# Squares over 1568 numbers, row sums out of the copy, mask products on GpSimd, and new instruction lists for a gated convolution pre-activation

## The chip, the cores and the metric

The kernel runs on the eight cores of one Trainium2 chip. Each core works on 8 of the 64 images, and no core talks to another. The metric is the device time in microseconds of the slowest core. Each core has five engines with lists of their own: TensorE (PE) for matmuls, VectorE (DVE), ScalarE (ACT), GpSimd (POOL), and SyncE (SP), which here only issues the DMAs of the images, the weights and the stores. Engines wait for one another through semaphores.

## The reference

The input is x of 64 images, 256 channels and 56 x 56 = 3136 pixels, with W1 (196 x 3136) and W2 (3136 x 196). What is computed, cut to its core:

```python
g = x.reshape(B, 32, 8, H, W)                  # 32 groups of 8 channels
m, s = mean(g, (2, 3, 4)), var(g, (2, 3, 4))
gn = ((g - m) / sqrt(s + 1e-5)).reshape(x.shape)
y = mean(gn, axis=1).reshape(b, h * w)         # one number for each pixel
y = relu(y @ W1.T)                             # 196 hidden units
y = sigmoid(y @ W2.T)                          # 3136 gates
idx = argsort(abs(y), axis=1)[:, :1568]        # the smaller half
y[rows, idx] = 0.0
out = x + broadcast(y to all 256 channels)
```

So for each image: the variance of each group, a mean over channels weighted by it, two small matrix products, the exact smaller half of the gates set to zero (with ties by index), and one add over the whole image.

## The kernel before

**Tiles.** `xs` holds six images in SBUF; images 6 and 7 reuse the slots of images 0 and 1, each half once the stores of that half have landed. A half image (`CUT` = 1568 pixels for all channels) is one load of 1568 KB. The 3136 pixels are split in 8 pieces of 392 numbers; an "add" takes one piece of both channel planes (784 numbers).

**Stages of an image n.** TensorE sums the channels of a group (`sums`, L331: sixteen matmuls in four parts). ScalarE sums these over the pixels (`sum_rows`, L548 and L551, whose output goes to an unread place) and separately copies them to `group_sums` (`keep_sums`, L572). From the first half's sum comes a pilot mean (`pilot`, `keep_pilot`), and ScalarE squares the image against it, 784 numbers at a time, eight times an image (`square`, L589, with an accumulator). Images 0 and 1 get their variance from VectorE (`half_statistics`, L759) instead. TensorE adds the squares over the groups (`var`), ScalarE takes them out (`variance_of`), GpSimd makes the coefficients (`coefficients`, L684 to L692), and TensorE makes the weighted channel mean of each pixel (`to_pixels`, L381).

**Stages of a pair of images.** Two images together go through the first layer (`first_layer`, L408, 28 matmuls, each of which the trace shows as two), the hidden units and the second layer (`second_layer`, L441), then the sigmoid into `gates` (L626). A search for the 1568th largest gate follows, ten rounds: VectorE counts (`count`, L788, one pass of 392 numbers with a sum, and a one-column xor, L790), TensorE totals over the partitions (`totals`, L449), VectorE narrows the value down (`narrow_down`, L794, L799). The mask comes next (`count_ties` and `mask`, L803 to L823): ties are counted, `larger` marks the gates above the value (L809), the split gates in `masks` are multiplied with "at least the value" (L812), a scan ranks the ties (L820), and two more passes (L822, L823) finish `masks`. TensorE then spreads each piece over the channels (`spread_piece`, L475) into one of three PSUM banks, and the add follows: on VectorE straight from PSUM (L748), or, for the pieces of `ON_POOL`, on GpSimd (L711) from a copy that ScalarE makes (`copy_spread`, L647). GpSimd also splits the gates for the spread's precision (`split`, L701).

**What sets the order.** Each engine runs a list written out by hand, one tuple a task. In TensorE's list `(S, n, a, b)` are sums, `(M, n)` and `(M0, n)` means, `(V, n)` the variance, `(X, n, a, b)` the pixels, `(L1, ...)`, `(H, ...)`, `(L2, ...)` the layers, `(T, pair, k)` the totals, `(SP, pair, a, b)` the spreads, and `(W, k)` k filler matmuls of 128 x 512 that compute nothing that is read (`keep_clock`, L489). In VectorE's list `(C, pair, k)`, `(ND, pair, k)`, `(CT, pair)`, `(MK, pair)` are count, narrow down, ties and mask, `(A, pair, i)` an add. A task that waits holds all behind it on its engine. `STORE_ENDS` cuts each image's stores.

## Time and profile before

| | us |
|---|---|
| median of 3 runs | 203.75 (201.81 to 203.77) |
| the profiled execution | 203.39 |
| its span on core 5, the slowest | 201.6 |
| spans of the other cores | 194.6 to 197.8 |
| mean granted TensorE clock, core 5 / all cores | 0.81 / 0.81 to 0.85 |

The span is from the first to the last instruction of the program on a core. Core 5 is the one that the rows below are of. "Granted clock" is the share of TensorE's full 2.4 GHz that it was given; the other level is 1.2 GHz. Busy times of different engines overlap, so they don't add up to the span. HBM traffic is 30.8 MB read and 25.7 MB written on a core.

### The profile page before, as it was taken

To read this page: it belongs to the slowest core of one execution; us is meant where nothing else is said; L and a number is where in the kernel's file an instruction comes from. 1 tells how busy PE (TensorE), PEld (TensorE's weight loads), DVE (VectorE), ACT (ScalarE), POOL (GpSimd) and SP (SyncE) were. 2 spreads that over 40 slices of the span, in tenths; PEclk is the share of its full clock that TensorE was granted. 3 is DMA by queue.
4 is the path that set the end of the run, shared out by engine and by line. 5 is a ranking of instruction groups with operands and counts; after the bars stand their busy time and mean duration, and the time that the engine had idled before them with its cause. 6 is when DMAs were issued, how large, how long until landed. Compare 5 with 4: busy or idle time off the path is not lost.

```text
span 201.6 us, 3362 instructions; the slowest of 8 cores (194.6 to 201.6 us)
## 1 busy us (share of the span) xinstructions
PE 147.8 (73%) x1251; PEld 62.3 (31%) x1251; DVE 120.0 (60%) x328; ACT 88.7 (44%) x225; POOL 55.8 (28%) x58
## 2 busy tenths in 40 slices
PE   0399899977776899999998999989999501127300
PEld 0133445512221352653535352343543100001000
DVE  0077972002752677942665856995758899889600
ACT  2003030003684898798898866688102620003200
POOL 0000101002100224202202025950206999008920
PEclk9999999696997875999699589987959955555555
DMA  6999999999999999967999999999102784707996
GB/s 149 305 307 324 364 317 250 158 355 338 324 331 334 328 329 347 408 218 179 272 394 297 226 338 356 382 357 353 58 0 106 309 367 178 314 5 278 365 386 248
DMA packets 13177, 56.72 MB, mean 281 GB/s; under 512 B 852, under 2 KB 2388, under 8 KB 13028
## 3 DMA queue, kind: packets, MB, share of 16 engines
q1 hardware_dynamic: 12872, 56.30, 83.5%
q10 hardware_dynamic: 288, 0.19, 0.4%
q8 instruction: 10, 0.16, 0.3%
q14 instruction: 7, 0.06, 0.1%
HBM read 30.80 MB, written 25.69 MB: 280 GB/s over the span
## 4 chain that ended last, share of the span: by engine, by line
PE 36%; DMA 22%; DVE 15%; SPq 9%; ACT 7%; POOL 4%; issue 2%; POOLq 1%; ACTq 0%; DVEq 0%
DMA xs<-x 22%; PE sums_ps L331 7%; PE net_bank L489 6%; PE net_bank L408 6%; SPq L251 5%; ACT marks L589 5%; PE spread_ps L475 5%; PE net_bank L441 5%; DVE marks L788 4%; PE stat_bank L381 4%; DVE small L790 4%; POOL xs L711 4%; DVE xs L748 3%; SPq L281 1%; DVE small L799 1%
## 5 line engine op out<-in xcount | busy, mean ns | idle before, releaser
L489 PE MATMUL net_bank<-count_consts 128*128 128x512 f16 x145 | 44.5, 434 | 9.2 <-DMA count_consts<-count_table 8.6
L589 ACT ACTIVATE marks<-xs,small 128x784 uint8<-128x784 f32 x48 | 45.6, 951 | 1.3
L748 DVE TENSOR_TENSOR xs<-xs,spread_ps 128x784 f32<-128x784 f32 x42 | 38.6, 966 | 9.8 <-PE spread_ps L475 9.7
L788 DVE TENSOR_SCALAR_CACHE_REDUCE marks<-gates,small 128x392 uint8<-128x392 f32 x40 | 24.8, 621 | 24.3 <-ACT gates L626 23.0
L331 PE MATMUL sums_ps<-xs,consts 128*32 128x392 f32 x256 | 29.7, 560 | 5.1 <-DMA xs<-x 5.1
L711 POOL TENSOR_TENSOR xs<-xs,w_sb 128x784 f32<-128x784 f32 x14 | 25.5, 1847 | 11.1 <-ACT w_sb L647 11.1
L475 PE MATMUL spread_ps<-masks,count_consts 128*128 128x392 bf16 x64 | 21.5, 409 | 7.3 <-DVE xs L748 3.8
L759 DVE BATCH_NORM_STATS2 masks<-xs 128x6 f32<-128x392 f32 x32 | 15.4, 554 | 13.8 <-DMA xs<-x 13.8
L711 POOL TENSOR_TENSOR xs<-xs,gate_copy 128x784 f32<-128x784 f32 x8 | 14.9, 1864 | 27.5 <-ACT gate_copy L647 27.5
L489 PEld LDWEIGHTS net_bank<-count_consts 128*128 128x128 f16 x145 | 13.6, 110 | 26.5 <-issue 9.4
L647 ACT COPY w_sb<-spread_ps 128x392 f32<-128x392 f32 x14 | 6.4, 491 | 28.6 <-PE spread_ps L475 28.6
L449 PE MATMUL count_bank<-count_consts,small 128*128 128x16 f16 x40 | 7.4, 186 | 14.7 <-DVE marks L788 14.2
L794 DVE SCALAR_TENSOR_TENSOR small<-count_bank,count_consts 128x16 int32<-128x16 f32 x40 | 6.8, 171 | 18.9 <-PE count_bank L449 18.9
L408 PE MATMUL net_bank<-w_sb,pixels 128*32 128x196 f32 (+1 forms) x224 | 16.8, 465 | 0.1
L684 POOL TENSOR_SCALAR small<-small 128x1 f32<-128x1 f32 x6 | 1.8, 297 | 48.5 <-ACT small L598 48.5
L441 PE MATMUL net_bank<-w_sb,hidden 128*32 128x392 f32 (+1 forms) x128 | 13.7, 518 | 1.9 <-DMA w_sb<-w_rest 1.1
L475 PEld LDWEIGHTS spread_ps<-masks,count_consts 128*128 128x128 bf16 x64 | 5.5, 106 | 27.0 <-DVE xs L748 18.0
L790 DVE TENSOR_TENSOR small<-small,count_consts 128x1 int32<-128x1 int32 x40 | 13.6, 340 | 0.0
L381 PE MATMUL stat_bank<-small,group_sums 128*128 128x4 f32 (+1 forms) x112 | 13.3, 243 | 0.0
L687 POOL TENSOR_TENSOR small<-small,consts 128x1 f32<-128x1 f32 x8 | 4.5, 563 | 30.7 <-ACT small L595 30.2
L381 PEld LDWEIGHTS stat_bank<-small,group_sums 128*128 128x128 f32 (+1 forms) x112 | 12.4, 178 | 0.5
L449 PEld LDWEIGHTS count_bank<-count_consts,small 128*128 128x128 f16 x40 | 4.3, 108 | 25.7 <-DVE marks L788 23.1
(67 smaller groups left out, 138.2 us busy)
## 6 DMA issues: line engine op xcount, KB each, us to landing
xs<-x SPq DMA_DIRECT2D x16, 1568.0 KB, 28.2
out<-xs SPq DMA_DIRECT2D x18, 784.0 KB, 8.9
out<-xs SPq DMA_DIRECT2D x5, 1568.0 KB, 6.1
w_sb<-w SPq DMA_DIRECT2D x1, 2352.0 KB, 30.5
out<-xs SPq DMA_DIRECT2D x5, 392.0 KB, 3.6
w_sb<-w SPq DMA_DIRECT2D x2, 784.0 KB, 36.1
out<-xs SPq DMA_DIRECT2D x1, 1176.0 KB, 6.5
w_sb<-w_rest SPq DMA_DIRECT2D x2, 392.0 KB, 36.4
```

The source lines that it names most:

```text
L331: last = t.matmul(sums_ps[32 * q:32 * q + 32, b, 0:PIECE], channel_to_rows, xs[:, n % SLOTS, t2, lo:lo + PIECE], start=t2 == 0, stop=t2 == 1)
L381: last = t.matmul(pixel_ps[0:m, k * QUARTERS:(k + 1) * QUARTERS], group_sums[:, lo:lo + m], coef, start=False, stop=k == CHUNKS - 1)
L408: last = t.matmul(parts_ps[32 * q:32 * q + 32, :], pixels[0:m, 2 * c:2 * c + 32], w1_sb[0:m, c, :], start=k == 0, stop=k == CHUNKS - 1)
L441: last = t.matmul(net_ps[32 * q:32 * q + 32, :], hidden[0:m, u, window:window + 2 * ROWS], w2_sb[0:m, u, half, q, :], start=c == 0, stop=c ...
L475: t.matmul(spread_ps[j % SPREADS][:, 0:PIECE], wide(terms[:, 2 * c + a:2 * c + a + 1], P), upper(masks[:, pair % 2, :]), start=True, stop= ...
L489: t.matmul(bank[:, :], before, before.unsqueeze(1).to_broadcast([P, 4, P]), start=True, stop=True)
L589: sc.activation(unread, xs[:, n % SLOTS, t2, lo:lo + CUT // 2], ACT.Square, bias=minus_shift[n % 2], accum_out=squares[n % 2][:, j:j + 1]) ...
L711: nc.gpsimd.tensor_tensor(values, values, gate, ALU.add).then_inc(pool_added, 1)
L748: v.tensor_tensor(values, values, gate, ALU.add).then_inc(added, 1)
L759: return v.bn_stats(stats[:, j * 6:j * 6 + 6], xs[:, n % SLOTS, t2, lo:lo + PIECE])
L788: v.tensor_scalar(ties, gates[:], value, None, ALU.is_lt, ALU.add, accum_out=below).then_inc(counted, 1)
L790: v.tensor_tensor(kept[:, ROWS:ROWS + 1], candidate, turn[:, k + 1:k + 2], ALU.bitwise_xor)
```

## The change

- `square`: four squares of 1568 numbers an image instead of eight of 784 (`PARTS` 8 to 4).
- `sum_rows` and `keep_sums` become one instruction for each half image: the copy into `group_sums` also sums its rows. `group_sums` and `row_sums` have two buffers each, so an image doesn't wait for the pixels of the one before.
- The mask: L809 and L812 leave VectorE. GpSimd gets `keep_large`: "at least the value", the product with `masks`, and "larger than the value", behind the end of the search (`value_found`); VectorE waits for them (`kept_made`) behind the scan.
- GpSimd's adds read from three rotating buffers of `gate_copy` instead of one buffer for the first pairs and the dead first-layer weights for the last ones; `dynamic_dma_scratch_size` is set to 4096, and `at_least` is a new tile.
- `ON_POOL`: GpSimd's adds per pair go from 2, 5, 9, 6 to 0, 10, 8, 6.
- `STORE_ENDS`: 38 stores instead of 29, with the loads of images 5, 6 and 7 between them; the first half of image 2 is loaded ahead of the weights.
- All five lists are in another order; the filler matmuls go from 151 to 112.

```diff
-PARTS = 8
+PARTS = 4
-ON_POOL = ((2, 4), (2, 6, 7, 10, 15), (2, 5, 7, 10, 11, 12, 13, 14, 15), (2, 5, 7, 10, 13, 15))
+ON_POOL = ((), (2, 3, 5, 9, 10, 11, 12, 13, 14, 15), (7, 9, 10, 11, 12, 13, 14, 15), (2, 6, 7, 12, 14, 15))
...
-                    if b == 0 and n:
-
-                        pe.wait_ge(sums_kept, n)
+                    if n:
+
+                        pe.wait_ge(rows_summed, 2 * (n - 1) + b + 1)
...
+            def sum_rows(n, h):
 
                 act.wait_ge(sums_made, 2 * n + h + 1)
...
+                if n >= 2:
+
+                    act.wait_ge(pixels_made, n - 1)
+                sc.activation(group_sums[:, n % 2, h * PIECE:(h + 1) * PIECE], sums_ps[:, h, 0:PIECE],
+                              ACT.Copy, accum_out=row_sums[n % 2][:, h:h + 1]).then_inc(rows_summed, 1)
...
-                    lo = h * CUT + s * CUT // 2
-                    sc.activation(unread, xs[:, n % SLOTS, t2, lo:lo + CUT // 2], ACT.Square,
+                    sc.activation(unread, xs[:, n % SLOTS, t2, h * CUT:(h + 1) * CUT], ACT.Square,
                                   bias=minus_shift[n % 2], accum_out=squares[n % 2][:, j:j + 1]).then_inc(squared, 1)
...
+                if pooled >= COPY_BUFFERS:
+
+                    act.wait_ge(pool_added, pooled - COPY_BUFFERS + 1)
...
+            def keep_large(pair):
+                masked = masks[:, pair % 2, :]
+                pool.wait_ge(value_found, pair + 1)
+                nc.gpsimd.tensor_scalar(at_least[:], gates[:], value, None, ALU.is_ge).then_inc(kept_made, 1)
+                pool.wait_ge(rest_made, pair * 2 + 2)
+                pool.wait_ge(kept_made, pair * 3 + 1)
+                nc.gpsimd.tensor_tensor(masked, masked, at_least[:], ALU.mult).then_inc(kept_made, 1)
+                nc.gpsimd.tensor_scalar(larger, gates[:], value, None, ALU.is_gt).then_inc(kept_made, 1)
...
-                v.tensor_scalar(larger, gate, value, None, ALU.is_gt)
-
-                dve.wait_ge(rest_made, pair * 2 + 2)
-                masked_half[0] = mark(v.scalar_tensor_tensor(masked, gate, value, masked, ALU.is_ge, ALU.mult))
...
                 step(v.tensor_tensor_scan(ranks[:], ties, ties, rank[:, 1:2], ALU.add, ALU.max))
-                wait_for(masked_half[0])
+                dve.wait_ge(kept_made, pair * 3 + 3)
```

GpSimd's list from the last coefficients (image 7) to its end, before; L711 are adds, L701 the splits of pair 3:

```order
L684 TENSOR_SCALAR small<-small 128x1
L687 TENSOR_TENSOR small<-small,consts 128x1
L692 TENSOR_TENSOR small<-consts,small 128x4
L711 TENSOR_TENSOR xs<-xs,gate_copy 128x2x392
L711 TENSOR_TENSOR xs<-xs,w_sb 128x2x392 x3
L701 TENSOR_TENSOR masks<-gates,narrow 128x392
L711 TENSOR_TENSOR xs<-xs,w_sb 128x2x392
L701 TENSOR_TENSOR masks<-masks,narrow 128x392
L711 TENSOR_TENSOR xs<-xs,w_sb 128x2x392 x10
```

The same place in GpSimd's list of the change, from behind the coefficients of image 7; L697 are the adds, L687 the splits, L703 to L707 are `keep_large` of pair 2 and then of pair 3:

```order
L697 TENSOR_TENSOR xs<-xs,gate_copy 128x2x392 x2
L703 TENSOR_SCALAR at_least<-gates,small 128x392
L706 TENSOR_TENSOR masks<-masks,at_least 128x392
L707 TENSOR_SCALAR marks<-gates,small 128x392
L697 TENSOR_TENSOR xs<-xs,gate_copy 128x2x392 x8
L687 TENSOR_TENSOR masks<-gates,narrow 128x392
L697 TENSOR_TENSOR xs<-xs,gate_copy 128x2x392 x2
L687 TENSOR_TENSOR masks<-masks,narrow 128x392
L697 TENSOR_TENSOR xs<-xs,gate_copy 128x2x392
L703 TENSOR_SCALAR at_least<-gates,small 128x392
L706 TENSOR_TENSOR masks<-masks,at_least 128x392
L707 TENSOR_SCALAR marks<-gates,small 128x392
```

Before, pair 1's adds are over when pair 2's mask is made. Now the last four of them, and then pair 2's own, stand directly behind pair 2's products, and one add of pair 2 (the first of a final x7 that follows these rows) stands behind pair 3's.

TensorE's list at the end of search 2 of the change; L439 are totals, L371 the pixels of image 7, L398 the first layer of pair 3, L442 the last total, of the ties, L465 spreads:

```order
L439 MATMUL count_bank<-count_consts,small 128x16
L371 MATMUL stat_bank<-small,group_sums 128x4 x5
L439 MATMUL count_bank<-count_consts,small 128x16
L398 MATMUL net_bank<-w_sb,pixels 32x196 x8
L442 MATMUL count_bank<-small,count_consts 128x1
L398 MATMUL net_bank<-w_sb,pixels 32x196 x16
L465 MATMUL spread_ps<-masks,count_consts 128x392 x2
L398 MATMUL net_bank<-w_sb,pixels 32x196 x4
L465 MATMUL spread_ps<-masks,count_consts 128x392 x2
```

And the same place before, where L449, L381, L408, L452 and L475 are the same tasks and L489 the filler:

```order
L449 MATMUL count_bank<-count_consts,small 128x16
L381 MATMUL stat_bank<-small,group_sums 128x4 x4
L489 MATMUL net_bank<-count_consts 128x512 x2
L452 MATMUL count_bank<-small,count_consts 128x1
L408 MATMUL net_bank<-w_sb,pixels 32x196 x28
L475 MATMUL spread_ps<-masks,count_consts 128x392 x3
```

Before, all 28 matmuls of the first layer stood behind filler and the search's last total. Now eight of them are ahead of that total, and the last four are behind the mask's first spreads.

## Rows read from the trace of the kernel before

**Rows 1.** The page's first part: busy us, share of the span, instructions of each engine.
```profile
PE 147.8 (73%) x1251; PEld 62.3 (31%) x1251; DVE 120.0 (60%) x328; ACT 88.7 (44%) x225; POOL 55.8 (28%) x58
```

**Rows 2.** Busy times in stretches of core 5, cut at VectorE's milestones: start:end, length, engines.
```profile
core 5: us, PE busy (x) PEld busy (x) DVE busy (x) ACT busy (x) POOL busy (x), PEclk, DMA share, GB/s
47.90:68.60 20.70, 16.05 (x138) 6.05 (x137) 10.48 (x52) 13.08 (x32) 1.87 (x2) 0.88 0.99 321
...
72.70:94.00 21.30, 20.89 (x242) 8.59 (x240) 12.87 (x17) 18.51 (x52) 4.76 (x5) 0.84 0.85 295
94.00:111.40 17.40, 16.66 (x144) 8.40 (x144) 11.21 (x52) 14.74 (x38) 3.92 (x8) 0.89 1.00 308
...
116.30:125.70 9.40, 9.38 (x105) 3.53 (x100) 5.53 (x7) 5.64 (x17) 3.84 (x3) 0.92 0.97 349
125.70:144.90 19.20, 17.82 (x143) 8.33 (x135) 15.44 (x56) 12.89 (x32) 9.37 (x11) 0.91 0.85 308
...
149.10:158.05 8.95, 8.79 (x76) 3.11 (x68) 5.62 (x7) 2.50 (x7) 4.74 (x3) 0.84 0.37 142
158.05:175.80 17.75, 2.82 (x14) 1.27 (x14) 16.44 (x52) 3.42 (x8) 13.41 (x9) 0.62 0.67 276
...
180.00:201.60 21.60, 7.04 (x16) 1.41 (x16) 8.99 (x10) 2.92 (x6) 10.89 (x6) 0.50 0.82 298
```

**Rows 3.** The chain that ended last, in order of time: start, us, what.
```profile
8.44 2.55 SPq L281
11.04 2.93 SPq L251
...
18.76 43.57 DMA xs<-x
```

**Rows 4.** DMA issues alone in 9:10.9 and 11.2:13.5: count, size, us to landing.
```profile
w_sb<-w SPq DMA_DIRECT2D x1, 784.0 KB, 37.4
...
xs<-x SPq DMA_DIRECT2D x1, 1568.0 KB, 38.6
```

**Rows 5.** Timeline in search 3, first GpSimd, then VectorE: start, us, what.
```profile
164.24 7.22 POOL L711 TENSOR_TENSOR xs<-xs,w_sb 128x784 f32<-128x784 f32 x4
...
164.30 1.80 DVE L790 TENSOR_TENSOR small<-small,count_consts 128x1 int32<-128x1 int32 x1
...
172.35 0.15 DVE L790 TENSOR_TENSOR small<-small,count_consts 128x1 int32<-128x1 int32 x1
...
173.69 0.15 DVE L790 TENSOR_TENSOR small<-small,count_consts 128x1 int32<-128x1 int32 x1
```

**Rows 6.** Groups by line: shapes, count, busy us, mean ns, idle before and its releaser.
```profile
L589 ACT ACTIVATE marks<-xs,small 128x784 uint8<-128x784 f32 x48 | 45.6, 951 | 1.3
...
L748 DVE TENSOR_TENSOR xs<-xs,spread_ps 128x784 f32<-128x784 f32 x42 | 38.6, 966 | 9.8 <-PE spread_ps L475 9.7
...
L572 ACT COPY group_sums<-sums_ps 128x784 f32<-128x784 f32 x8 | 6.4, 806 | 0.3 <-PE stat_bank L381 0.3
...
L551 ACT ACTIVATE marks<-sums_ps 128x392 uint8<-128x392 f32 x12 | 6.0, 498 | 7.3 <-PE sums_ps L331 6.8
```

**Rows 7.** The same view: the two mask steps, and GpSimd's nearest instructions.
```profile
L701 POOL TENSOR_TENSOR masks<-masks,narrow 128x392 f32<-128x392 f32 x4 | 3.7, 937 | 1.9 <-ACT narrow L634 1.9
...
L812 DVE SCALAR_TENSOR_TENSOR masks<-gates,small,masks 128x392 f32<-128x392 f32 x4 | 2.5, 621 | 0.0
...
L684 POOL TENSOR_SCALAR small<-small 128x1 f32<-128x1 f32 x6 | 1.8, 297 | 48.5 <-ACT small L598 48.5
...
L809 DVE TENSOR_SCALAR marks<-gates,small 128x392 uint8<-128x392 f32 x4 | 1.7, 415 | 0.0
```

**Rows 8.** TensorE's timeline, two first layers; from the chain, six filler matmuls.
```profile
146.18 4.95 PE L408 MATMUL net_bank<-w_sb,pixels 16*32 16x196 f32 x56
...
86.59 1.87 PE L408 MATMUL net_bank<-w_sb,pixels 128*32 128x196 f32 x40
...
140.12 1.31 PE net_bank L489 x6
```

325 lines of the change are left out of this document (158 added, 167 removed).

## The prediction

> **What bounds the kernel now.** I read the page's busy times first: TensorE 73% of the span, VectorE 60%, ScalarE 44%, GpSimd 28% [rows 1]. No engine is full, so work taken off one of them is not time by itself. Then I cut core 5's span at the milestones of VectorE's list, because that list runs pair by pair: search, mask, adds, next search. The searches take 20.7, 17.4, 19.2 and 17.75 us; the stretches from a mask to the next search 21.3, 9.4 and 8.95; the last adds and stores 21.6 [rows 2]. What lies between these rows are the four masks, 4.1, 4.9, 4.2 and 4.2, and 47.9 us come before the first search. Together they are the span, and the change is costed against them. In every stretch up to 144.9 the DMA engines are busy for 0.85 or more [rows 2]; behind it a chain of waits through VectorE, TensorE and ScalarE sets the time, and at the end the stores.
>
> **Start.** The first half of image 2 now goes ahead of the weights. Before, the last weight piece was issued at 8.44 and the half at 11.04 [rows 3]; they took 37.4 and 38.6 us [rows 4] and landed at 45.8 and 49.6. The two change places among the same bytes, so the last weight lands at about 49.6: **+3.8**, since pair 0's gate waits for it.
>
> **Search 0.** TensorE works its list in order. In both kernels a sum of image 3 stands between two totals of the search and waits for a landing at 18.76 + 43.57 = 62.3 [rows 3]. Before, it stood behind the seventh total; now behind the fifth, so more rounds are left after the stall but less time is lost in it. A free round is 173.69 - 172.35 = 1.34 us [rows 5]. From 62.3 I count 1.4 for its eight matmuls and 6.2 for the totals left, 69.9; with its start at 51.7 the search lasts 18.2 instead of 20.7: **-2.5**.
>
> **From mask 0 to search 1.** All sixteen adds of pair 0 go to VectorE, three of them into search 1. Thirteen at 38.6 / 42 = 0.92 us [rows 6] are 12.0, the lower bound; the upper one is the old 21.3. TensorE was busy for 20.89 of it at a granted clock of 0.84 [rows 2]; the same work at the full level is 0.84 x 20.9 = 17.5, and three spreads and a part of image 2's pixels leave the stretch. ScalarE no longer holds it back: a square of 784 numbers takes 0.951, one of 1568 an estimated 1.6, because 392 numbers more cost 0.806 - 0.498 = 0.31 in the rows that differ in size alone [rows 6]. That is 0.3 less for each pair of squares, and as many accumulator reads go. I take 17.7, near TensorE's work: **-3.6**. ScalarE's 88.7 us [rows 1] fall to about 70, but only such pieces reach the chain.
>
> **Search 1, mask 1, search 2.** Three adds inside search 1 cost about 0.5 each beyond the wait for the total. A sum of image 6 stands in front of total 6; I put its landing at 104 to 105, about 3 us after its turn. Less filler returns some of that: 19.7, **+2.3**. Mask 1 is **-0.5**. Image 7 lands some 6 us earlier by the finer interleaving of stores and loads; I cost that at nothing, as pair 2's search covers it. Pair 2's first layer began behind the last total of search 1 and held up the spreads beyond the mask; now most of it is done before that total, so the stretch to search 2 goes from 9.4 to 7.0: **-2.4**. Search 2 loses its five VectorE adds and 28 of its 33 filler matmuls, and runs beside GpSimd's adds as before: 16.8 for 19.2, **-2.4**.
>
> **The mask products.** L809 and L812, 0.415 and 0.621, leave VectorE [rows 7]: 1.04 us of 4.2. GpSimd takes three instructions, and the trace has no tensor_scalar of this size there. Lower bound: its form on one column, 0.297. Upper: the tensor_tensor on the same 392 columns, 0.937 [rows 7]. I take 0.45 for a comparison, which reads one such input instead of two, and 0.94 for the product: 1.85. Beside VectorE's own steps that would leave a mask of 3.5 us. But the trace shows the two engines excluding each other. The xor on one column (L790) takes 0.15 while GpSimd is idle. Beside queued adds it takes 1.80: it starts at 164.30, just behind the first of four adds that begin at 164.24 and take 7.22, and it lasts as long as that add does; the adds follow one another without a gap [rows 5]. The xor reads two SBUF operands, and so do L806, L820, L822 and L823 in the mask.
>
> The Trainium skill (SBUF — State Buffer, section SBUF: two separate sides) states an exclusive lock between a VectorE op with two SBUF inputs and a GpSimd op, held for a whole instruction. By that rule the move to GpSimd works against itself; the xor rows agree with it.
>
> Counted in turns, masks 0 and 1 take 4.4: the products hold L806 back to 1.7 us, and the scan then runs from 2.2 to 3.2. **+0.3** for mask 0. In pair 2 the order shows eight adds right behind the products, four of them with copies already made, and an add of 1.85 slips in ahead of two or three of VectorE's last steps: 8.0 to 9.8. I take 8.9, **+4.7**. In pair 3 one add stands there: 6.2, **+2.0**.
>
> **To search 3, and search 3.** Before, TensorE began pair 3's first layer behind the last total and at the low clock, 4.95 us from 146.18, so to 2 us beyond mask 2 [rows 8]; now two sevenths lie ahead of that total and only the last seventh behind the first spread, and seven adds at 0.92 and 0.4 us in front give 6.8 for 8.95: **-2.15**. In search 3 eight adds and two splits of GpSimd lie beside the ten rounds, some starting late because their spread stands behind a total in TensorE's list, and VectorE has an add of its own inside: 18.5 to 20.5, I take 19.5 for 17.75, **+1.75**. The 24 filler matmuls in it take 1.31 / 6 = 0.22 us each at the high level [rows 8] and fit into the rounds; at twice that, the seven before the last total cost up to 1.9.
>
> **The end.** 6.4 MB of stores fill 21.6 us at 298 GB/s [rows 2]. GpSimd has six adds as before. Two 1568 KB stores come last instead of five smaller ones, but the queue is full of older ones by then: **-0.1**, at most +2.
>
> **Sum:** 3.8 - 2.5 + 0.3 - 3.6 + 2.3 - 0.5 - 2.4 - 2.4 + 4.7 - 2.15 + 1.75 + 2.0 - 0.1 = +1.2. The profiled span of 201.6 becomes 202.8, and with the 1.8 us around it (203.39 against 201.6) the time 204.6. That execution lies 0.4 below the median of 203.75, so this is +0.4%: **no change that can be measured** (a measurement of this kernel tells about 1%).
>
> **Rivals.**
> Faster: the port's turns fall otherwise. VectorE's short gaps between mask steps may let it keep the port, or GpSimd's adds may not be ready. Then masks 2 and 3 cost 4.4 and search 3 its old 17.75: 4.5 + 1.8 + 1.75 = 8.0 less, about 196.6. For it: the sum is 5 us ahead by the end of search 2. Against it: in the xor rows the next add always starts at once. It decides if mask 2 takes under 6 us.
> Slower: TensorE's clock. The granted clock is 0.89 in search 1 and 0.91 in search 2 [rows 2], with 24 and 33 filler matmuls; now 3 and 5 are left. A first layer takes 4.95 us for its 56 rows of matmuls at the low level and 1.87 / 40 x 56 = 2.6 at the high one [rows 8]. Search 1 has 16.66 of TensorE busy, less 24 x 0.22 of filler, plus this layer, 14 us in 19.7; at the low level it would exceed it. This decides if the clock between mask 0 and mask 2 falls under 0.75: +5, about 209.6. For it: search 3 has almost no filler and the end none, and they are at 0.62 and 0.50 [rows 2].
> ScalarE counts for more: if the gates of pairs 2 and 3 wait for squares too, 2 us each, 200.6.
>
> **Chances.** My sum 0.40, covering 201.5 to 207; faster by the port or by ScalarE 0.35, 195 to 201; slower by the clock 0.25, 206 to 211. Of the sum's share 0.03 lies below the 1% line at 201.7 and 0.10 above the other at 205.8. So faster 0.38, within 1% 0.27, slower 0.35. The range leaves out about a tenth at each side: 196 to 209.
>
> **What would show it.** Right: the first count at 51 to 52; search 1 ending near 111 and search 2 near 140; mask 2 at 8 to 9.8 us, its scan or the two steps behind it stretched to 1.5 us and more; mask 3 near 6; ScalarE busy near 70. Wrong: products on GpSimd over 0.95 us; mask steps at their old lengths beside running adds; a first count at 48; a granted clock far off 0.85; more than 23 us from the last mask to the end.

## The result and the profile after

The changed kernel takes **228.4 us** (median of 4 runs, 227.2 to 229.4) against 202.8 us (201.4 to 203.8) for the kernel before on the same chip: ratio **1.123 [1.108, 1.138]**, slower by 12%. I had predicted 204.6 with a range of 196 to 209. The profiled execution took 227.89 us; its slowest core is core 0 with a span of 226.1. Some executions of any of these kernels run slower than the rest, and a ratio compares the others alone; of e2 only one of four, at 219.35 us, was such, so it has none.

First the page's busy times, which answer to [rows 1], and two of its rows of 40 equal slices of the span (each digit the granted clock or the DMA engines' busy share, in tenths):

```profile
PE 163.1 (72%) x1232; PEld 68.7 (30%) x1232; DVE 124.6 (55%) x318; ACT 75.0 (33%) x175; POOL 75.5 (33%) x72
...
PEclk9999575899955579995555859695555555579785
DMA  5999999999999729999958658483048644227995
```

ScalarE did get its work taken away (88.7 to 75.0, I had said about 70). But TensorE's busy time rose by 15 us with 19 fewer matmuls: 19 of the 40 slices show its low level (5, which is 1.2 GHz), for 11 before, 8 of those at the end:

```profile
PEclk9999999696997875999699589987959955555555
```

And the DMA engines, full until 145 us before, have gaps from 80 us on.

The windows of core 0, cut as in [rows 2] at VectorE's milestones: search 0, adds 0, search 1, the stretch to search 2, search 2, mask 2, the stretch to search 3, search 3, the end.

```profile
core 0: us, PE busy (x) PEld busy (x) DVE busy (x) ACT busy (x) POOL busy (x), PEclk, DMA share, GB/s
53.80:72.80 19.00, 15.62 (x110) 6.23 (x111) 10.48 (x52) 11.44 (x23) 2.92 (x5) 0.70 0.97 312
77.90:97.70 19.80, 18.84 (x235) 9.02 (x230) 12.24 (x14) 11.26 (x32) 2.12 (x6) 0.90 0.73 209
97.70:124.30 26.60, 19.64 (x162) 10.10 (x166) 13.60 (x54) 14.49 (x31) 2.91 (x5) 0.59 0.85 280
130.00:140.40 10.40, 10.24 (x76) 4.36 (x76) 5.93 (x9) 4.84 (x14) 4.74 (x5) 0.69 0.66 216
140.40:157.20 16.80, 12.10 (x94) 6.61 (x98) 13.98 (x51) 8.82 (x21) 10.13 (x9) 0.79 0.57 222
157.20:166.00 8.80, 4.82 (x50) 1.79 (x42) 6.72 (x9) 1.01 (x3) 8.57 (x6) 0.50 0.27 102
166.00:177.30 11.30, 11.10 (x53) 2.65 (x53) 6.58 (x8) 1.50 (x4) 4.90 (x3) 0.50 0.75 284
177.30:196.80 19.50, 12.44 (x37) 3.38 (x38) 17.42 (x53) 3.85 (x8) 13.10 (x9) 0.50 0.39 155
203.30:226.10 22.80, 10.16 (x37) 3.62 (x37) 9.02 (x11) 2.82 (x6) 10.98 (x6) 0.75 0.83 300
```

One core is a shaky base, since cores differ by over 10 us in one stretch (search 1 of the changed kernel takes 17.3 to 28.7). So from here on I compare means over the eight cores of a profiled execution, each stretch cut at the same milestones (first count, tie count and end of mask of each pair). "To 1" is the stretch from mask 0 to search 1. The executions were made on several chips, and a part that no edit touches moves too: the changed kernel, e2, e3, e5 and e13 have the same lists up to the first count, and it comes at 54.6, 53.3, 54.5, 53.7 and 52.9. So a difference in the start of under 2 us says little.

| | start | s0 | m0 | to 1 | s1 | m1 | to 2 | s2 | m2 | to 3 | s3 | m3 | end | sum |
|---|---|---|---|---|---|---|---|---|---|---|---|---|---|---|
| before | 47.2 | 18.0 | 4.2 | 22.1 | 17.0 | 4.4 | 9.0 | 18.7 | 4.1 | 7.5 | 17.8 | 4.1 | 22.3 | 196.5 |
| after | 54.6 | 16.0 | 5.3 | 20.8 | 24.6 | 5.7 | 9.7 | 16.1 | 8.8 | 11.3 | 19.4 | 6.6 | 22.9 | 221.7 |
| new operations, old order | 47.3 | 18.2 | 4.2 | 21.2 | 17.0 | 4.4 | 8.8 | 18.8 | 4.1 | 7.3 | 17.8 | 4.1 | 22.5 | 195.5 |
| the same + products | 46.9 | 18.5 | 7.5 | 21.4 | 16.8 | 5.6 | 8.5 | 18.4 | 5.6 | 6.9 | 17.8 | 5.5 | 22.3 | 201.6 |
| loads (e1) | 67.6 | 13.9 | 5.6 | 21.2 | 19.1 | 5.7 | 10.1 | 15.9 | 8.8 | 11.3 | 19.4 | 6.6 | 22.8 | 227.8 |
| adds held (e5) | 53.7 | 15.4 | 5.4 | 21.5 | 25.2 | 5.7 | 9.6 | 16.2 | 5.7 | 12.2 | 19.3 | 5.1 | 24.8 | 219.9 |
| start, filler, load (e9) | 47.6 | 22.7 | 5.7 | 22.1 | 20.4 | 5.7 | 10.5 | 16.4 | 8.8 | 11.3 | 19.4 | 6.6 | 22.0 | 219.2 |
| first layers back (e13) | 52.9 | 16.7 | 5.3 | 21.0 | 23.6 | 5.5 | 8.7 | 15.8 | 8.6 | 10.2 | 19.2 | 6.6 | 23.3 | 217.4 |
| all put back (e14) | 46.6 | 22.2 | 4.4 | 19.6 | 19.5 | 4.1 | 10.6 | 15.9 | 4.1 | 8.8 | 18.7 | 5.1 | 24.1 | 203.8 |
| search 0 spread (e18) | 46.5 | 14.4 | 4.1 | 28.1 | 16.9 | 4.3 | 9.4 | 18.7 | 4.1 | 7.1 | 17.8 | 4.1 | 22.1 | 197.6 |

So of the 25 us: start +7.4, search 1 +7.6, mask 2 +4.7, to search 3 +3.8, mask 3 +2.5, search 3 +1.6, the other masks and the end +3.0, search 0, search 2 and the adds of pair 0 -5.9, to search 2 +0.7. Three suspects stand in the trace.

**Late loads.** TensorE's waits in search 1 (timeline, sums only), and the piece of the chain of waits before the last of them:

```profile
98.07 0.87 PE L322 MATMUL sums_ps<-xs,consts 128*32 128x392 f32 x8 [0.55 <-DMA xs<-x]
...
108.11 1.54 PE L322 MATMUL sums_ps<-xs,consts 128*32 128x392 f32 x8 [3.91 <-DMA xs<-x]
...
113.79 1.54 PE L322 MATMUL sums_ps<-xs,consts 128*32 128x392 f32 x8 [1.96 <-DMA xs<-x]
```

```profile
89.36 14.04 DMA out<-xs
103.42 10.32 DMA xs<-x
```

Image 6's second half is issued only when the store has landed, at 103.4, and lands at 113.7. Cores of the same execution show what such waits are worth. Search 1 on core 2, where the halves landed 5 to 8 us earlier, and what TensorE waited for DMAs in it on core 0 and then on core 2 (in total, times, longest):

```profile
98.60:115.90 17.30, 15.66 (x162) 8.11 (x158) 12.97 (x55) 14.24 (x31) 2.91 (x5) 0.81 0.85 262
```

```profile
PE sums_ps L322 <- DMA xs<-x: 6.4, 3, 3.9
```

```profile
PE sums_ps L322 <- DMA xs<-x: 0.5, 1, 0.5
```

With 0.5 us of these waits search 1 takes 17.3, with 6.4 it takes 26.6; the mean of the eight cores is 5.3. Before, one core waited 0.6 there and the others not at all. The rest of the difference goes with the granted clock, 0.81 on core 2 and 0.59 on core 0.

**GpSimd beside VectorE.** Mask 2 in the timeline, GpSimd and VectorE:

```profile
157.28 1.29 POOL L703 TENSOR_SCALAR at_least<-gates,small 128x392 f32<-128x392 f32 x1 [2.11 <-DVE small L794]
...
158.72 1.02 POOL L706 TENSOR_TENSOR masks<-masks,at_least 128x392 f32<-128x392 f32 x1
...
159.71 1.93 POOL L707 TENSOR_SCALAR marks<-gates,small 128x392 uint8<-128x392 f32 x1
161.61 6.07 POOL L697 TENSOR_TENSOR xs<-xs,gate_copy 128x784 f32<-128x784 f32 x3
161.74 2.12 DVE L818 SCALAR_TENSOR_TENSOR marks<-ranks,marks 128x392 uint8<-128x392 int16 x1 [1.18 <-POOL marks L707]
...
163.90 2.08 DVE L819 TENSOR_TENSOR masks<-masks,marks 128x392 f32<-128x392 f32 x1
```

VectorE's last two mask steps take 2.12 and 2.08 us beside adds of 6.07 / 3 = 2.02, for 0.57 each before.

**TensorE's clock.** TensorE idles for 4.02 us in that mask and does the second layer behind it at the low level, 1.54 us for eight matmuls:

```profile
166.04 0.51 PE L465 MATMUL spread_ps<-masks,count_consts 128*128 128x392 bf16 x1 [4.02 <-DVE masks L819]
...
171.03 1.54 PE L431 MATMUL net_bank<-w_sb,hidden 68*32 68x392 f32 x8
```

This idle time did not bring the level down on this core. The level had fallen at 153.4, inside search 2, which has 5 filler matmuls for 33; the windows on both sides of that:

```profile
146.60:153.40 6.80, 3.89 (x45) 2.10 (x44) 5.89 (x21) 3.87 (x12) 4.24 (x6) 1.00 0.75 298
153.40:157.20 3.80, 2.55 (x16) 2.46 (x20) 3.06 (x13) 0.43 (x2) 1.77 (x1) 0.51 0.21 84
```

On five of the eight cores it fell in search 2 and stayed low through the mask; on all eight the stretch to search 3 has 0.50 or 0.51.

### The profile page after: what moved, and what is told of

The parts are those of the page before. It is cut to its first block, busy times and chain, and to the rows that moved or that the text cites. A ratio compares the mean times of both kernels' runs of the same rounds, so it can differ in the third digit from the quotient of the medians.

```text
span 226.1 us, 3301 instructions; the slowest of 8 cores (215.3 to 226.1 us)
## 1 busy us (share of the span) xinstructions
PE 163.1 (72%) x1232; PEld 68.7 (30%) x1232; DVE 124.6 (55%) x318; ACT 75.0 (33%) x175; POOL 75.5 (33%) x72
## 4 chain that ended last, share of the span: by engine, by line
PE 32%; DMA 30%; DVE 18%; SPq 8%; POOL 5%; issue 1%; POOLq 1%; ACT 1%; DVEq 0%; ACTq 0%
DMA xs<-x 23%; PE sums_ps L322 8%; DMA out<-xs 6%; PE spread_ps L465 5%; PE net_bank L479 5%; PE net_bank L431 4%; PE stat_bank L371 4%; DVE marks L783 4%; DVE xs L743 4%; DVE small L785 4%; SPq L240 3%; DVE marks L818 2%; PE net_bank L398 2%; SPq L269 2%; SPq L267 2%; POOL marks L707 2%
## 5 line engine op out<-in xcount | busy, mean ns | idle before, releaser
L479 PE MATMUL net_bank<-count_consts 128*128 128x512 f16 x104 | 41.8, 515 | 12.2 <-DMA count_consts<-count_table 11.3
L697 POOL TENSOR_TENSOR xs<-xs,gate_copy 128x784 f32<-128x784 f32 x24 | 44.5, 1869 | 15.2 <-ACT gate_copy L634 15.2
L322 PE MATMUL sums_ps<-xs,consts 128*32 128x392 f32 x256 | 39.5, 710 | 9.3 <-DMA xs<-x 9.3
L743 DVE TENSOR_TENSOR xs<-xs,spread_ps 128x784 f32<-128x784 f32 x40 | 37.3, 967 | 14.5 <-PE spread_ps L465 14.2
L573 ACT ACTIVATE marks<-xs,small 128x1568 uint8<-128x1568 f32 x24 | 38.4, 1601 | 0.6
L783 DVE TENSOR_SCALAR_CACHE_REDUCE marks<-gates,small 128x392 uint8<-128x392 f32 x40 | 24.8, 621 | 23.5 <-ACT gates L615 22.3
L465 PE MATMUL spread_ps<-masks,count_consts 128*128 128x392 bf16 x64 | 25.2, 429 | 10.7 <-DVE masks L819 8.5
L634 ACT COPY gate_copy<-spread_ps 128x392 f32<-128x392 f32 x24 | 11.3, 487 | 42.9 <-PE spread_ps L465 37.0
L754 DVE BATCH_NORM_STATS2 masks<-xs 128x6 f32<-128x392 f32 x32 | 15.4, 554 | 14.5 <-DMA xs<-x 14.5
L371 PEld LDWEIGHTS stat_bank<-small,group_sums 128*128 128x128 f32 (+1 forms) x112 | 19.0, 237 | 5.5 <-issue 4.4
L670 POOL TENSOR_SCALAR small<-small 128x1 f32<-128x1 f32 x6 | 1.8, 306 | 54.6 <-ACT small L584 54.6
L789 DVE SCALAR_TENSOR_TENSOR small<-count_bank,count_consts 128x16 int32<-128x16 f32 x40 | 6.9, 172 | 23.8 <-PE count_bank L439 23.6
L542 ACT ACTIVATE group_sums<-sums_ps 128x392 f32<-128x392 f32 x16 | 7.9, 497 | 34.8 <-PE sums_ps L322 34.8
L371 PE MATMUL stat_bank<-small,group_sums 128*128 128x4 f32 (+1 forms) x112 | 19.4, 281 | 0.0
L439 PE MATMUL count_bank<-count_consts,small 128*128 128x16 f16 x40 | 7.7, 192 | 13.1 <-DVE marks L783 12.8
L785 DVE TENSOR_TENSOR small<-small,count_consts 128x1 int32<-128x1 int32 x40 | 17.0, 425 | 0.0
L398 PE MATMUL net_bank<-w_sb,pixels 128*32 128x196 f32 (+1 forms) x224 | 16.5, 427 | 0.5 <-ACT pixels L595 0.5
L431 PE MATMUL net_bank<-w_sb,hidden 128*32 128x392 f32 (+1 forms) x128 | 16.2, 613 | 0.3 <-ACT hidden L607 0.3
L465 PEld LDWEIGHTS spread_ps<-masks,count_consts 128*128 128x128 bf16 x64 | 6.5, 113 | 32.6 <-DVE xs L743 12.7
L439 PEld LDWEIGHTS count_bank<-count_consts,small 128*128 128x128 f16 x40 | 4.7, 118 | 31.4 <-DVE marks L783 27.8
## 6 DMA issues: line engine op xcount, KB each, us to landing
xs<-x SPq DMA_DIRECT2D x16, 1568.0 KB, 22.1
```

The source lines that it names most:

```text
L322: last = t.matmul(sums_ps[32 * q:32 * q + 32, b, 0:PIECE], channel_to_rows, xs[:, n % SLOTS, t2, lo:lo + PIECE], start=t2 == 0, stop=t2 == 1)
L371: last = t.matmul(pixel_ps[0:m, k * QUARTERS:(k + 1) * QUARTERS], group_sums[:, n % 2, lo:lo + m], coef, start=False, stop=k == CHUNKS - 1)
L398: last = t.matmul(parts_ps[32 * q:32 * q + 32, :], pixels[0:m, 2 * c:2 * c + 32], w1_sb[0:m, c, :], start=k == 0, stop=k == CHUNKS - 1)
L431: last = t.matmul(net_ps[32 * q:32 * q + 32, :], hidden[0:m, u, window:window + 2 * ROWS], w2_sb[0:m, u, half, q, :], start=c == 0, stop=c ...
L465: t.matmul(spread_ps[j % SPREADS][:, 0:PIECE], wide(terms[:, 2 * c + a:2 * c + a + 1], P), upper(masks[:, pair % 2, :]), start=True, stop= ...
L479: t.matmul(bank[:, :], before, before.unsqueeze(1).to_broadcast([P, 4, P]), start=True, stop=True)
```

## The experiments

Each edit is made to the kernel named. Ratios are to the kernel before, run on the same chip.

### One suspect at a time

**e1, loads.** The changed kernel with

```diff
-(L, 1, 1), (L, 2, 0), (W1,), (WE,), ... (L, 5, 0), (S, 0, 0, 1), (S, 0, 1, 4), (L, 5, 1)
+(L, 1, 1), (W1,), (WE,), ... (L, 2, 0), ... (L, 5, 0), (L, 5, 1), (S, 0, 0, 1), (S, 0, 1, 4)
```

> The changed kernel with two transfers of SP's list put back: the second half of image 5 is issued ahead of image 0's first two stores (it stood behind them, was issued at 84.12 and landed at 98.02), and the first half of image 2 behind the weights. Load theory: TensorE takes its list in order, so the sums of images 5 and 6 that wait for late halves (stalls of 3.91 and 1.96 us inside search 1) hold up the totals behind them. Then the second half of image 5 lands near 84 to 88, both halves of image 6 by about 105 and those of image 7 by about 127, search 1 falls from 26.6 to about 20 on core 0, the first count starts 2 to 3 us earlier, and the time falls from 228.4 to about 219. Clock theory (TensorE at its low level in search 1): the loads land earlier, but search 1 keeps 24 us or more, and the time stays over 224. Port theory (GpSimd's products and adds against VectorE): masks 5.1, 5.7, 8.8, 6.6 as in the changed kernel.

Measured: 233.9 us, ratio 1.156 [1.145, 1.168], slower still. Search 1 did what I said (24.6 to 19.1), though it began 11.6 us later, at 108.3 for 96.7. But TensorE's new list has image 2's sums ahead of pair 0's network, so it stood there until the half landed:

```profile
50.12 1.53 PE L322 MATMUL sums_ps<-xs,consts 128*32 128x392 f32 x8 [8.53 <-DMA xs<-x]
```

and did that network at the low level; the first count came at 67.6. Two lists have to be moved together.

This run also shows what the clock is worth in search 1. On cores 1 and 4 TensorE waits 0.8 us for image halves there, and the windows of it are:

```profile
105.80:124.50 18.70, 17.00 (x162) 8.33 (x158) 12.96 (x54) 13.58 (x30) 2.90 (x5) 0.70 0.77 255
```

```profile
105.60:121.10 15.50, 13.39 (x166) 7.39 (x162) 12.85 (x54) 13.31 (x31) 2.91 (x5) 0.97 0.88 288
```

18.7 us at a granted clock of 0.70, 15.5 at 0.97. The second is less than the 17.0 before: with the halves in time and the high level, the new list's search 1 is not slow.

**e2, products back on VectorE.** `(KL, p)` leaves GpSimd's list, and VectorE's mask has its two steps again.

> The changed kernel with the mask products back on VectorE (is_gt before, is_ge times mask behind the inverted rest, as in the kernel before); all lists otherwise as changed. Port theory: GpSimd's three steps (1.28 + 1.02 + 1.60 = 3.9 us) both come after VectorE's own steps and shut it out, and in pairs 2 and 3 the adds behind them do too. Then masks 0 and 1 go from 5.1 and 5.7 to 4.2 to 4.9, and masks 2 and 3 from 8.8 and 6.6 to values that tell what the adds alone cost: near 4.4 if the products were all of it, 7 to 8 and 5 to 6 if the adds behind them are. The time falls by 3 to 8 us, to 220 to 225. Clock and load theories: search 1 and the stretches to search 2 and 3 stay at 26, 10 and 11 us, and the time falls by no more than the mask steps do.

Measured: 219.35 us in the one execution that can be compared (1.09 of the kernel before, without an interval), 225.1 to 226.2 in the three others. Of what the products cost here it tells little; the lengths of the masks are steadier. In the profiled execution (225.3 us) masks 0 and 1 went from 5.3 and 5.7 to 4.6 and 4.3, but masks 2 and 3 from 8.8 and 6.6 only to 8.7 and 6.5. In those two the queued adds alone cost as much, whoever makes the products.

**e3, filler.** `(W, 3)` behind ten totals of searches 1 and 2 each, `(W, 8)` ahead of the first spreads of pairs 1 and 2.

> The changed kernel with filler matmuls added to TensorE's list: 3 behind each of the first ten totals of searches 1 and 2 (60 in all) and 8 ahead of the first spread of pairs 1 and 2. Clock theory: TensorE was at the low level (1.2 GHz) for 102 to 126 and 129 to 136 us because it had been idle in between, and sums, spreads and first layers take 1.54 us there for 0.87 at the high one. With the filler the granted clock of 82 to 150 us goes from about 0.7 to 0.9, search 1 falls by 4 to 6 us, the stretches to search 2 and to search 3 by 2 to 4 each, and the time to 215 to 220. Load theory: search 1 still ends on the halves of images 5 and 6 (landing 98, 108, 114), so it keeps 25 us or more; the filler is work in the way, and the time is 228 to 232. Port theory: masks unchanged.

Measured: 224.7 us, 1.115 [1.109, 1.122]. Search 1 kept 25.8 with a granted clock of 0.74 to 0.93 there, for 0.51 to 0.81. So the clock alone does not make its length: the waits for late halves stayed (2.4 to 6.2 us by core), and the filler is work too. The stretch to search 3 split by core, a small experiment of its own. Same instructions, core 0 and then core 2:

```profile
163.10:174.40 11.30, 11.10 (x53) 2.64 (x53) 6.62 (x9) 1.50 (x4) 4.90 (x3) 0.50 0.76 282
```

```profile
158.90:167.10 8.20, 7.85 (x53) 2.41 (x53) 6.62 (x9) 1.49 (x4) 4.25 (x3) 0.79 0.68 256
```

At a granted clock of 0.50 it takes 11.3 us, at 0.79 8.2: the level is worth 3.1 us there. With filler in search 2 every core kept the high level up to 157.9 us or later, to the last part of mask 2, and fell there or just behind it, in or behind 4.3 us without work; three cores came back within 3.5 us, five did not before search 3.

**e4, all three.**

> The three edits before at once: loads, products and filler. If each cause is a part of its own, the gains add: 228.4 less about 9, 4 to 8 and 8 gives 203 to 208, near the kernel before. If they cover each other (TensorE is idle, and so at the low level, because the loads are late), two of them alone give what all give, and the filler adds little to the loads.

Measured: 232.0 us, 1.151 [1.145, 1.157]: the start of e1 again (67.0), with search 1 at 18.8. The gains don't add up, as e1 brings its own loss.

**e5, adds held.** GpSimd's list gets a wait for the finished mask behind `(KL, 2)` and `(KL, 3)`:

```diff
+                pool.wait_ge(masked_made, pair + 1)
```

> The changed kernel with GpSimd's adds behind the products of pairs 2 and 3 held until VectorE has finished that pair's mask (GpSimd waits for the finished mask; the products themselves stay where they are). Port theory: VectorE's last two mask steps took 2.12 and 2.08 us beside queued adds instead of 0.57 each, and waited for the products; with the adds held, mask 2 becomes like mask 1, 5.1 to 5.7 instead of 8.8, and mask 3 5.1 to 5.7 instead of 6.6. TensorE then idles 3 us less before the first spread of pair 2. If it keeps its high level through this, the stretch to search 3 goes from 11.3 to 8.2 as well, as on those cores of the filler run that were at the high level there; the held adds come 3 us later relative to the mask and lie in search 3. Time 221 to 226. Rival: the mask's length is VectorE's own, or the products': mask 2 stays at 7 us or more, and the adds only come later: 228 to 232.

Measured: 225.5 us, 1.122 [1.115, 1.129]. Mask 2 in the timeline of core 0:

```profile
160.41 0.57 DVE L821 SCALAR_TENSOR_TENSOR marks<-ranks,marks 128x392 uint8<-128x392 int16 x1 [1.18 <-POOL marks L707]
...
161.01 0.57 DVE L822 TENSOR_TENSOR masks<-masks,marks 128x392 f32<-128x392 f32 x1
```

2.12 and 2.08 us became 0.57 and 0.57: that GpSimd's adds stretched them is shown for these two steps. Masks 2 and 3 lost 4.6 us together, and 2.8 came back behind them (to search 3 +0.9, end +1.9); that the held adds, which are still to be done, are the reason is likely and not shown. The ratio did not move by what can be measured.

### The start: a square of four

**e6, start.** The changed kernel with `(L, 2, 0)` behind the weights and image 2's sums, pilot and squares behind pair 0's gate, on all three lists.

> The changed kernel with the start put back on three lists: the first half of image 2 behind the weights on SP's list, its sums and pilot on TensorE's list between the first totals of search 0, and its row sums and squares on ScalarE's behind pair 0's split. The run that moved the loads alone had its first count at 64 to 69 us, because TensorE stood at image 2's sums until 50.1 and then did pair 0's network at its low level. Order theory: with the sums behind the gate too, the first count comes back to 46.5 to 48 us (kernel before: 46.5 to 47.9), 6 to 8 us earlier than in the changed kernel, while search 0 is up to 3 us longer as before. The time falls by 3 to 6 us, to 222 to 225, unless the later loads give it all back (rival: search 1 waits for images 5 and 6 all the same and ends where it did, 228).

Measured: 228.2 us, 1.135 [1.126, 1.145]; first count at 53.2, not 47. The weights landed at 45.3, but TensorE was slow.

**e9, old filler at the start too,** and the second half of image 5 ahead of the stores. (Ahead of the first total stand 32 filler matmuls in the changed kernel, 64 in the kernel before and 62 here, not the 35 and 79 of the text below.)

> The changed kernel with three things of the old order put back: the start of TensorE's list up to pair 0's counts with its old filler (the changed list has 35 filler matmuls there, the old one has 79), image 2's first half behind the weights with its sums behind the gate, and the second half of image 5 ahead of the first stores. In the run that moved the first half of image 2 and its sums alone, the weights landed at 45.3 us but TensorE was at its low level from 23 to 51 us and took until 56 for pair 0's network, which in the old list is done at 47. Clock theory for the start: with the filler the first count comes at 46 to 48 us on every core. Load theory for search 1: the second half of image 5 lands at about 80 and image 6 at about 100 to 105, so search 1 falls from 24.5 (mean over the cores) to 16 to 18. Together 7 and 7 us: 213 to 216. If the start is back but search 1 stays over 22, search 1's loss is not the loads' but the order of TensorE's list (first layers and spreads between the totals).

Measured: 224.6 us, 1.102 [1.094, 1.109]; first count at 47.6.

**e16, filler alone:** 73 filler matmuls where the change has 29, nothing moved.

> The changed kernel with filler matmuls alone added at the start of TensorE's list (73 ahead of pair 0's second layer, where the change has 29; nothing else moved, and the first half of image 2 still loads ahead of the weights). With the runs so far it makes a square: first count on the mean of the cores 54.6 us with late weights and little filler (changed kernel), 53.2 with early weights and little filler, 47.6 with early weights and the old filler. If the start is at its low level because it is idle, and the clock is the larger part, this one gives 51.5 to 53 (the last weight lands at 51.6, and only the last quarter of the second layer is behind it); if the late weights are what counts, 54 or more. The time falls by 0 to 3 us, as search 0 takes back what it has to wait for image 3.

Measured: 224.6 us, 1.115 [1.103, 1.128]; first count at 52.4. The stretch from 28 to 46 us on core 0, in e6 (early weights, little filler), e16 (late, filler) and e9 (early, filler):

```profile
28.00:46.00 18.00, 15.97 (x91) 8.98 (x83) 4.18 (x11) 1.36 (x7) 0.76 (x2) 0.50 0.99 273
```

```profile
28.00:46.00 18.00, 17.62 (x171) 8.91 (x171) 3.17 (x9) 1.97 (x9) 0.76 (x2) 1.00 1.01 274
```

```profile
28.00:46.00 18.00, 17.76 (x175) 8.52 (x174) 4.43 (x12) 1.77 (x9) 0.75 (x2) 0.91 0.99 254
```

At 0.50 TensorE is busy for 16 us with 91 matmuls, at 1.00 it does 171. The square of first counts: 54.6 (late weights, little filler), 53.2 (early, little), 52.4 (late, filler), 47.6 (early, filler). Five kernels with the changed start give 52.9 to 54.6, so what either edit brings alone, 1.4 and 2.2, is hardly clear of that; both bring 5 to 7. The time from the last weight's landing to the first count (mean of the cores) says why each hides the other: 1.9 us before (45.3 to 47.2) and 3.8 in the changed kernel (50.8 to 54.6), but 7.9 in e6, 1.8 in e16 and 1.6 in e9. With early weights and little filler TensorE's work is what is late, with filler and late weights it is the weights. But e9 gave it back in search 0 (16.0 to 22.7, for 18.0 before), which has image 2's sums in it again; what makes it longer than before is not taken apart. Start and search 0 together are 70.6 in the changed kernel, 70.3 in e9 and 65.2 before.

### Operations or order

**e7, new operations in the old order.** Squares over 1568, row sums out of the copy, both double buffers; lists, adds, stores and copies as before; products on VectorE.

> The kernel before with the new operations but the old order: squares over 1568 numbers, row sums out of the copy of the group sums, two group-sum and row-sum buffers; all five lists, the share of adds and the stores as before, mask products on VectorE. Theory: ScalarE's work falls from 88.7 to about 75 us, and that work is not on the path but in few places (mask 0 to search 1), so the time is 199 to 203, ratio 0.98 to 1.00. Rival: the longer squares (1.6 us, not to be interrupted) hold row sums and splits back and it is slower, 204 to 207. If it is slow by more than 3%, the operations and not the lists are to blame for part of the loss.

Measured: 200.6 us, 0.999 [0.994, 1.004]. 14 us of ScalarE's work gone, no gain.

**e8, with the products on GpSimd.**

> The same with the mask products on GpSimd as well, each ahead of that pair's own adds. In the old order no adds of GpSimd stand beside the masks except where a list puts them. Port theory: each mask becomes 5.1 to 5.7 instead of 4.1 (the products take 3.9 us in turns with VectorE's steps), so 4 to 6 us in all, ratio to the kernel before 1.01 to 1.03. Rival (the products are hidden as meant): masks 4.1 or less, no loss.

Measured: 208.6 us, 1.026 [1.015, 1.037]. Masks 1 to 3 take 5.5 to 5.6 for 4.1 to 4.4, mask 0 7.5: on GpSimd's list the products stand behind image 2's coefficients there. Over e7 that is 2.7%, the price of the products in this order. What is left to the changed kernel, 1.123 / 1.026 = 1.09, is the new lists with all that goes with them: loads, stores, share of adds, copies and filler.

**e10, the kernel before without filler behind search 0.** The 61 matmuls are left out; they compute nothing that is read.

> The kernel before without any filler matmul behind search 0 (the start and search 0 keep theirs; searches 1 and 2 lose theirs, 57 in all, and the few between them). It tells what the filler is worth by itself, in the old order. Clock theory: the granted clock of 111 to 160 us falls from about 0.88 to 0.65 to 0.75, the stretches to search 2 and 3 and searches 1 and 2 become 2 to 3 us longer in all, and the time 205 to 208. Rival: in the old order TensorE has enough of its own work there and VectorE's rounds set the searches, so the filler is worth under 1 us: 201 to 203.

Measured: 209.0 us, 1.026 [1.020, 1.033]. In the table's terms search 2 grew by 2.2 (18.7 to 20.9), the stretches behind masks 0 to 2 by 3.1 together, search 1 by 1.0. Overall, the mean span of the cores is 5.6 us longer than that of the kernel before on the same chip.

**e11, the late half alone.** e7 with `(L, 5, 1)` behind the first two stores.

> The kernel with the new operations in the old order (200.6 us), with one transfer moved: the second half of image 5 is issued behind the first two stores of image 0, as in the changed kernel, not ahead of them. Load theory: the DMA engines have little to do while that issue waits for the first adds, the half lands at about 90 to 97 instead of about 80, images 6 and 7 some us later too, and search 1 (mean 16.8 us) and the stretch behind it grow by 4 to 7 us together: 204 to 208. Rival: the half is not needed before its sums come in TensorE's list behind pair 1's second layer, and the DMA time is made up behind it: 200 to 202.

Measured: 203.9 us against 203.75 on that chip, 1.002 [0.998, 1.006]. The half landed at 91.6 on the mean for 83.8 in e7. The mean span of the cores is that of the kernel before on the same chip (198.7 both), where e7's was 1.1 below it (195.9 against 196.9), so the late half costs about 1 us. This run is milder than the changed kernel: the half was issued at 73.4 to 75.1 here and at 79.6 to 85.3 there, behind adds that come later, and image 6's second half landed at 106.4 against 111.5. The other difference, that in the changed kernel sums of images 5 and 6 stand further forward among the totals, is read from the lists.

### What is left

**e12, everything put back:** e9 + products on VectorE + adds held + e3's filler.

> The changed lists with all suspects taken out: start and loads as in the run with the old start, products back on VectorE, GpSimd's adds held until masks 2 and 3 are made, 3 filler matmuls behind each total of searches 1 and 2 and 8 ahead of the first spreads of pairs 1 and 2. If the causes found (late loads, low clock, GpSimd against VectorE) are all there are, the time comes back to 201 to 206. If it stays above 208, the new order itself (first layers, pixels and spreads of other pairs between the totals, more adds inside search 3) costs time by a cause of its own, to be read from the parts that stay long.

Measured: 215.2 us, 1.055 [1.049, 1.062].

**e13, first layers back.** The changed kernel with

```diff
-(T, 1, 8), (L1, 2, 0, 3), (T, 1, 9), (L1, 2, 3, 6), (T, 1, 10), (L1, 2, 6, 7)
+(T, 1, 8), (T, 1, 9), (T, 1, 10), (L1, 2, 0, 7)
```

and pair 3's alike.

> The changed kernel with the first layers of pairs 2 and 3 put back behind the last total of searches 1 and 2 on TensorE's list (the change had moved six and six of their sevenths, and the spread of pair 1's last add, ahead of it or between). All else as changed. Theory: the move that I counted as a gain was a loss twice: in search 1 the sevenths stand in front of the last totals (the last three rounds take 2.6 to 2.8 us for 1.33), and in pair 2 TensorE has nothing left to do while mask 2 is made, idles 4 us and does the second layer at its low level (stretch to search 3 11.3 us, on three cores of the filler run at the high level 8.2). Then search 1 falls from 24.6 to about 21 (mean of the cores), the stretch to search 2 grows by 0 to 2, search 2 falls to about 15, the stretch to search 3 falls to 8 to 9: 5 to 8 us less than 228. Rival: the first layer only moves (what leaves the search comes back behind it, and the stretch to search 3 keeps 11): 226 to 230.

Measured: 221.5 us, 1.101 [1.094, 1.109]. Search 1 -1.0, to search 2 -1.0, to search 3 -1.1 on the mean; less than I expected of each, and the start, which the edit does not touch, is 1.7 shorter too. The level did not come back either: the stretch to search 3 is 10.1 to 10.4 us long on all cores at a granted clock of 0.50 to 0.58, with 45 matmuls in it for 53. So the stretch lost work, not its low level: idle time in the mask, which the first layer now fills, is not all that brings the level down.

**e14, e12 with the first layers back.**

> The run with all suspects put back (ratio 1.055 to the kernel before), with the first layers of pairs 2 and 3 behind the last totals as well. If they are the largest part of what was left, the ratio falls to 1.02 to 1.03: search 1 from 21.2 to 18, the stretch to search 3 from 10.4 to 8. If it stays at 1.05, the first layers are not what costs in the new order.

Measured: 209.2 us, 1.035 [1.028, 1.041], clear of e12's 1.055 [1.049, 1.062]. That is what shows that the moved first layers cost, 2% there. With all these edits in, 3.5% is left, most in searches 0 and 1 (+4.2 and +2.5 on the kernel before), some in the stretches to 2 and 3, the end, mask 3 and search 3 (+1.6, +1.3, +1.8, +1.0, +0.9), while search 2 and the adds of pair 0 are shorter.

**e15, sums spread out.** e7 with TensorE's list in three searches laid out for short rounds:

```diff
-(T, 0, 3), (S, 2, 2, 4), (T, 0, 4), ... (T, 0, 6), (S, 3, 0, 2), (T, 0, 7)
+(T, 0, 5), (S, 2, 2, 3), (T, 0, 6), (S, 2, 3, 4), (T, 0, 7), ... (T, 0, 9), (S, 3, 0, 1), (T, 0, 10)
```

> An attempt to beat both: the new operations in the old order (0.999 of the kernel before), with TensorE's list in searches 0, 1 and 2 laid out so that no round of the search carries more than it can hide. A free round takes 1.33 us and hides about 1.1 of TensorE's work beside the total; the old list puts two quarters of an image's sums (16 matmuls, 1.74 us) or seven pixel steps (1.64) between two totals, and such rounds take 1.8 to 2.8. Now it is one quarter of the sums or at most four or five pixel steps, the quarter that waits for a landing stands a round later, and sums 6, 2 and 3 go behind pair 2's first layer, into mask 1. Theory (the totals behind TensorE's list set the searches): search 0 from 18.2 to about 16, search 1 from 17.0 to 14.5, search 2 from 18.8 to 17.5, 3 to 5 us in all: 196 to 198, ratio 0.975 to 0.985. Rival (the landings set it): the searches end sooner but the stretches between them, bound by the loads of images 4 to 7 and the work behind them, grow by as much: ratio 0.995 to 1.00.

Measured: 216.9 us, 1.071 [1.064, 1.078]. Search 0 fell to 14.2, better than expected, and all else up to search 3 but the masks grew: 28.3 to search 1, then 19.9, 13.6, 23.8 and 8.8, for 21.2, 17.0, 8.8, 18.8 and 7.3 in e7. **e17, the same with its filler back:**

> The kernel with the sums spread out, with filler put back into the rounds that have room (73 filler matmuls in the three searches for 46; the old order has 83). Clock theory: that run lost not by its order but because its filler was thinned: its granted clock was 0.75 to 0.79 for 0.82 to 0.87 in the old order. With the filler back the clock is 0.82 or more, searches 1 and 2 fall from 19.9 and 23.8 to 15 to 17 and 18 to 19, and the time from 216.9 to 200 to 204. Rival (displaced work): the sums, pixels and squares that left the searches lie in the stretches behind them, on TensorE and ScalarE, at either level: the stretch to search 1 stays at 26 or more and the time over 208.

Measured: 216.5 us, 1.072 [1.063, 1.080]. The granted clock rose from 0.75 to 0.79 to 0.77 to 0.84, less than I expected, and searches 1 and 2 keep 19.4 and 23.4. On core 3 search 1 takes 18.8 at a granted clock of 1.00, where e7's mean is 17.0: the clock is not the main cause. **e18, search 0 alone:**

> The new operations in the old order with search 0 alone laid out anew, with its filler (28 matmuls for 26). Search 0 falls from 18.2 to 14 to 15. If image 3's sums, its pilot and ScalarE's squares behind them are only displaced, the stretch to search 1 grows from 21.2 to 25 or more and the time is 200 to 203 (ratio 0.995 to 1.01); if the gain holds, it grows by less than 2 and the ratio is 0.985 to 0.99, which would beat both kernels.

Measured: 203.5 us, 1.004 [0.998, 1.010]. Search 0 is 3.8 shorter, the stretch behind it 6.9 longer. Windows of search 0 and that stretch, core 4, e7 and then e18:

```profile
48.00:65.00 17.00, 14.98 (x122) 5.40 (x122) 10.51 (x52) 10.13 (x22) 1.85 (x2) 0.89 0.98 318
69.40:89.80 20.40, 19.85 (x253) 9.57 (x253) 12.55 (x16) 15.67 (x38) 4.80 (x5) 1.00 0.98 353
```

```profile
48.20:62.10 13.90, 12.39 (x106) 4.63 (x106) 10.48 (x51) 6.82 (x15) 1.87 (x2) 1.00 0.99 314
66.30:91.50 25.20, 23.84 (x283) 11.29 (x283) 12.54 (x16) 19.21 (x46) 5.86 (x8) 0.93 0.96 331
```

16 matmuls and 3.3 us of ScalarE have left the search, and 30 matmuls and 3.5 us of ScalarE have joined the stretch. VectorE's waits in that stretch, e7 and then e18 (in total, times, longest):

```profile
DVE marks L809 <- ACT gates L631: 6.0, 1, 6.0
DVE xs L769 <- PE spread_ps L475: 1.9, 1, 1.9
```

```profile
DVE xs L760 <- PE spread_ps L475: 6.7, 1, 6.7
DVE marks L800 <- ACT gates L622: 6.0, 1, 6.0
```

VectorE has the mask done sooner and waits 4.8 us longer for the first spread, which stands behind image 3's sums and image 2's pixels in TensorE's list; and it waits as long as ever for the next gates. Image 2's pixels start at 68.62 in e7 and at 70.42 in e18:

```profile
68.62 0.42 PE L377 MATMUL stat_bank<-small 128*128 128x28 f32 x2
```

```profile
70.42 0.32 PE L377 MATMUL stat_bank<-small 128*128 128x28 f32 x2
```

That the work is displaced is shown: every core starts its first add later than in e7's mean of 70.6 us (70.7 to 74.8) although its mask ends earlier. The start of search 1 hangs on the next pair's chain (sums, squares, variance, pixels, network), and a shorter search 0 does not start that earlier. Why the stretch grew by 3.1 us more than search 0 lost is not shown.

## Why the prediction was wrong

- **The start (+3.8; measured +7.4).** The step "the last weight lands at about 49.6" was short: on the mean it landed 5.5 us later than before (50.8 for 45.3), not 3.8. And it left out TensorE's work behind it, with 32 filler matmuls for 64: 3.8 us from there to the first count for 1.9, which filler alone brings back to 1.8 (e16). I named the clock as a rival, but only for the stretch from mask 0 to mask 2.
- **Search 0 and search 2 (-2.5, -2.4; measured -2.0, -2.6).** Right in size. For search 0 that is partly luck: I worked from core 5, whose search 0 takes 20.7 for a mean of 18.0, and forecast its end at 69.9, 1.3 later than there; it ends at 70.6, 5.4 later than the mean before. As savings they are doubtful: e18 shows that work taken out of search 0 comes back.
- **Mask 0 to search 1 (-3.6; measured -1.3).** 17.7 assumed TensorE's work at the full level and nothing beside it; core 0 takes 19.8 at a granted clock of 0.90, busy for 18.84 of it.
- **Search 1 (+2.3; measured +7.6).** The failed step is the landing of image 6, "I put its landing at 104 to 105"; it was 108.1 and 113.8. I read the order of SP's list but did not follow that image 5's second half waits there for a store, and image 6 behind it for others. One wait of about 3 us became up to three that take 5.3 on the mean. With that half on time (and the old start) they take 1.9 and search 1 20.4 (e9), 3.4 above before for the 2.3 I had worked out. The second part missed is the clock, put at nothing in the sum: 3.2 us between two cores of e1.
- **To search 2 (-2.4; measured +0.7) and to search 3 (-2.15; measured +3.8).** "Now most of it is done before that total" was counted as a gain. It leaves TensorE idle for 4.02 us of the mask, and the stretch behind it is bound by TensorE, busy for 11.10 of 11.3 us at 0.50, where I had counted VectorE's adds alone. The level is worth 3.1 us there (e3). Thinned filler had brought it down in search 2 on most cores, before that idle time. That the move itself was a loss is shown by e14 against e12, 1.035 for 1.055.
- **Mask 2 (+4.7, measured +4.7).** Right, and by the mechanism given, but the number has luck in it. I took 4.4 for the mask with the products and 4.5 for the adds; without queued adds it takes 5.7, and they cost 3.1 (e5). The Trainium skill (SBUF — State Buffer, section SBUF: two separate sides) states a lock held for a whole instruction between a VectorE step with two SBUF inputs and a GpSimd one; 2.12 and 2.08 us beside queued adds against 0.57 and 0.57 without (e5) agree with it.
- **Masks 0, 1 and 3 (+0.3, -0.5, +2.0; measured +1.1, +1.3, +2.5).** Here the products were mis-sized: I took 1.85 us for the three; on core 0 they take 1.28, 1.02 and 1.60 on the mean, 3.9 together. "0.45 for a comparison, which reads one such input" was wrong. The Trainium skill (GPSIMD Engine Reference, section Engine selection) calls operations with one input roughly line-rate there; 1.28 us for 392 columns, more than the 1.02 of the product with two inputs, does not agree, and the measurement decides.

```profile
L707 POOL TENSOR_SCALAR marks<-gates,small 128x392 uint8<-128x392 f32 x4 | 6.4, 1595 | 0.0
L703 POOL TENSOR_SCALAR at_least<-gates,small 128x392 f32<-128x392 f32 x4 | 5.1, 1279 | 10.3 <-DVE small L794 10.3
...
L706 POOL TENSOR_TENSOR masks<-masks,at_least 128x392 f32<-128x392 f32 x4 | 4.1, 1018 | 0.6
```

- **Search 3 (+1.75; measured +1.6) and the end (-0.1; +0.6).** Right.
- **The rivals.** The faster one, by the port, asked for a mask 2 under 6 us, and it took 8.8. The slower one, by TensorE's clock at +5, pointed the right way (0.59 in search 1 of core 0, under my 0.75), at a fifth of the loss. It explains a part of search 1 (e1's cores 1 and 4), of the start and of the stretch to search 3. The sum of independent terms was the deeper fault: the causes cover each other (the square of the start), so neither undoing one nor adding up all of them gives the total.

What stays open: the 3.5% left in e14 lie mostly in searches 0 and 1, where more work of other images stands between the totals. e15 to e18 make displaced work the likely cause, but no run takes it apart in the changed lists. What the late half alone costs in the changed kernel is not measured either: search 1 is 4.2 us shorter in e9, which changes the start too, and e11's half was less late.

None of these kernels is faster than the kernel before; e7 equals it.

## What to carry to other kernels

Where several engines work through lists in order, a shorter stretch is a gain only if the chain that starts the next one starts earlier too; ask of every piece moved out of a wait which later wait it now stands in. Work that TensorE has during a wait can be worth its place: moved ahead, it stands in front of something else, and with the filler thinned as well the stretches behind ran at the low level. And follow each load through the queue's own list, with the stores that it waits behind, before giving it a landing time.

## What the runs showed of the hardware

- GpSimd compares 392 float columns with a scalar in 1.28 us, more than the 1.02 us of a product of two such tiles. With an 8-bit output it is 1.26 to 1.27 in 14 of 32 rows of the changed kernel (four on each core) and 1.92 to 1.93 in the other 18, and in just these VectorE's scan had begun 0.2 to 0.7 us earlier. So the mean of 1.60 is one of two values, and the output's type is not what makes it longer.
- The same 53 matmuls of one stretch took 11.10 us of TensorE at a granted clock of 0.50 and 7.85 at 0.79, in one execution on different cores (e3).
- Taking 61 filler matmuls out of a tuned kernel made it 2.6% slower (e10), although nothing reads what they compute, and although TensorE's filler was busy for 24.7 us instead of 44.5.
